# Attention layer with int8 feed-forward on one core: new step orders, a second projection bank at the start, warm-up matmuls, and attention sums that leave PSUM by ScalarE

## What was changed

1. All five step lists but SP's are written in another order.
2. `WARM = 26` matmuls of `ones` by `ones` (one row, 128 columns) into `mix_ps` stand at the head of TensorE's stream, ahead of the wait for the weights. Nothing reads their result.
3. `HEAD_TILES = (1, 2, 3)`: the projections of tiles 1 to 3 go into `dense_ps`.
4. For tiles 0 to 12, N is split. n u (ScalarE) copies the 272 columns of `mix_ps` into `mixs` (fp32, two slots); r u (VectorE) takes the reciprocal of the denominators out of `mixs`; N u (GpSimd) multiplies into `att`. The first W of tiles 1 to 13 waits for the copy instead of the product. Tiles 13 to 15 keep N on VectorE. `rden` has two slots.
5. Branches for further variants (`LINEAR_ACT`, the kinds d and l on ScalarE, `fw_ok`, `qscf`) are added; `LINEAR_ACT` is False and no list names them.

```diff
+LINEAR_ACT = False
+HEAD_TILES = (1, 2, 3, )
+WARM = 26
+NORM_FAST = 13
...
-        P0 P1 P2 T0 T1 F0 F1 F2 F3 F4 T2 F5 F6 G0 F7 F8 F9 P3 F10 F11 F12 P4 S0 S1 F13 F14 F15 P5 S2 F16 F17 T3 F18 S3 F19 F20
+        P0 P1 P2 T0 P3 T1 F0 F1 F2 F3 T2 F4 F5 F6 P4 F7 F8 F9 G0 F10 P5 F11 F12 T3 S0 F13 F14 F15 G1 S1 T4 F16 F17 F18 S2 S3
...
+def in_dense(step):
+    return step[0] in "UMDL" or step[0] == "P" and step[1] in HEAD_TILES
...
-SIDE_USES = [step for step in steps("tensor") if step[0] in "PTG"]
-DENSE_USES = [step for step in steps("tensor") if step[0] in "UMDL"]
+SIDE_USES = [step for step in steps("tensor") if step[0] in "PTG" and not in_dense(step)]
+DENSE_USES = [step for step in steps("tensor") if in_dense(step)]
...
+                elif kind == "N":
+                    pool.wait_ge(den_ok, u + 1)
+                    shares = mixs[:, u % 2, :].rearrange("p (h c) -> p h c", c=VA)
+                    pool.tensor_tensor(att[:, u, :].rearrange("p (h d) -> p h d", d=DH), shares[:, :, 0:DH],
+                                       rden[:, u % 2, :].unsqueeze(2).broadcast_to([128, HEADS, DH]), ALU.mult).then_inc(att_ok, 1)
...
+                elif kind == "n":
+                    act.wait_ge(weighed, LAST_SCORE[u] + 1)
+                    need(act, att_ok, u - 1)
+                    act.activation(mixs[:, u % 2, :], mix_ps[:, 0:HEADS * VA], ACT.Copy).then_inc(mixed_ok, 1)
...
+                elif kind == "r":
+                    dve.wait_ge(mixed_ok, u + 1)
+                    dve.reciprocal(rden[:, u % 2, :], mixs[:, u % 2, :].rearrange("p (h c) -> p h c", c=VA)[:, :, DH])\
+                        .then_inc(den_ok, 1)
...
             pe.wait_ge(ones_set, 1)
+            for _ in range(WARM):
+                pe.matmul(mix_ps[:, 0:128], ones[:, :], ones[:, :], start=True, stop=True)
             pe.wait_ge(weights_in, 16 * 2)
...
                     if u == FIRST_SCORE[tile]:
-                        need(pe, att_ok, tile)
+                        if tile <= NORM_FAST:
+                            need(pe, mixed_ok, tile)
+                        else:
+                            need(pe, att_ok, tile)
```

More of the change, by code:

```diff
@@ L103 @@
+        W154 S157 W155 D6 S158 S159 W156 L6 W157 W158 W159 D7 U8 M8 L7 D8 L8
     """,
     "scalar": """
[L105 to L108, removed]
@@ L207, in build @@
         prob = sb("prob", [128, PROB_RING, 512], bf16)
-        rden = sb("rden", [128, HEADS], fp32)
+        rden = sb("rden", [128, 2, HEADS], fp32)
         att = sb("att", [128, ALL, HID], bf16)
@@ L226, in build @@
         qsc = sb("qsc", [128, ALL], bf16)
+        qscf = sb("qscf", [128, ALL], fp32)
+        mixs = sb("mixs", [128, 2, HEADS * VA], fp32)
         qrec = sb("qrec", [128, ALL], fp32)
@@ L274, in dense_at, with project_bank @@
             return DENSE_USES.index((kind, p))
+        def project_bank(u):
+            if u in HEAD_TILES:
+                return dense_ps, dense_full, dense_free, dense_at("P", u)
+            return side_ps, side_full, side_free, side_at("P", u)
         def tiles_of(p):
@@ L418, in _ @@
                 elif kind == "p":
-                    act.wait_ge(side_full, side_at("P", u) + 1)
-                    act.activation(qkv[:, u, :, 0:VAT + DH], side_ps[:, 0:PC].rearrange("p (g c) -> p g c", g=GROUPS),
-                                   ACT.Copy).then_inc(side_free, 1)
+                    bank, filled, freed, uses = project_bank(u)
+                    act.wait_ge(filled, uses + 1)
+                    act.activation(qkv[:, u, :, 0:VAT + DH], bank[:, 0:PC].rearrange("p (g c) -> p g c", g=GROUPS),
+                                   ACT.Copy).then_inc(freed, 1)
                 elif kind == "t":
@@ L541, in _ @@
                     dve.wait_ge(qsc_ok, done)
+                    if LINEAR_ACT and u not in FAST:
+                        dve.tensor_copy(qscf[:, part], qsc[:, part])
                     dve.reciprocal(qrec[:, part], qsc[:, part]).then_inc(qrec_ok, len(ms))
@@ L632, in _ @@
                         pe.wait_ge(xt_in[(0, 2, TILES).index(u)], 16)
-                    pe.matmul(side_ps[:, 0:PC], ones[:, :], bqkv[:, :], start=True, stop=False)
+                    bank, filled, _, _ = project_bank(u)
+                    pe.matmul(bank[:, 0:PC], ones[:, :], bqkv[:, :], start=True, stop=False)
                     for c in range(KC):
-                        mm = pe.matmul(side_ps[:, 0:PC], xt[:, c, TOK * u:TOK * (u + 1)], wqkv[:, c, :],
+                        mm = pe.matmul(bank[:, 0:PC], xt[:, c, TOK * u:TOK * (u + 1)], wqkv[:, c, :],
                                        start=False, stop=c == KC - 1)
-                    mm.then_inc(side_full, 1)
+                    mm.then_inc(filled, 1)
                 elif kind == "T":
```

108 lines of the change are left out of this document (67 added, 41 removed).

## The computation

```python
q = rope((x @ Wq + bq).reshape(b, t, 16, 16)); k = rope((x @ Wk + bk).reshape(b, t, 4, 16)); v = (x @ Wv + bv).reshape(b, t, 4, 16)
attn = where(causal, einsum('bikgd,bjkd->bkgij', qg, k) * 0.25, finfo.min)
out = einsum('bkgij,bjkd->bikgd', softmax(attn), v).reshape(b, t, 256) @ Wo
x = layernorm(x + out)
q8, in_scale = per_token_quant_int8(x)          # absmax / 127, round, clip
ffn = (q8 @ weight.T) * in_scale * w_scale + bias   # to float16
return layernorm(x + ffn)
```

## Where the time went without the edit

| | |
|---|---|
| median of 3 runs | 174.61 us (174.49 to 174.62) |
| the profiled execution | 174.22 us |
| its span, first to last instruction | 172.3 us |
| TensorE matmuls busy | 147.3 us (85%) in 1552 |
| TensorE weight loads busy | 87.3 us (51%) |
| VectorE busy | 140.8 us (82%) |
| ScalarE busy | 123.0 us (71%) |
| GpSimd busy | 85.7 us (50%) |

### One profiled run, no edit

One profiled execution on the slowest core, in us unless ns is written; L12 is line 12 of the kernel. 1 busy time (PEld: TensorE's weight loads), 2 busy tenths in 40 slices (PEclk: granted clock), 3 DMA queues, 4 the chain that ended last, 5 costly groups with the idle time before them and its releaser, 6 DMA issues. The chain is left out here.

```text
span 172.3 us, 4469 instructions
## 1 busy us (share of the span) xinstructions
PE 147.3 (85%) x1552; PEld 87.3 (51%) x1552; DVE 140.8 (82%) x345; ACT 123.0 (71%) x231; POOL 85.7 (50%) x191
## 2 busy tenths in 40 slices
PE   1768999999999999999999989999999988893330
PEld 0154464565665556656676456655666554551100
DVE  3408789898899599899899789989999997787582
ACT  3244577887797879898988776989878898993000
POOL 1051794224078868213899996032488504465111
PEclk9999999999999999999999999999999999997555
DMA  5986000000000001000000101000001200001101
GB/s 138 259 142 186 2 5 0 4 4 0 10 4 0 6 0 65 1 6 1 2 8 0 56 12 59 8 0 8 0 2 47 80 4 2 2 4 61 61 0 61
DMA packets 5463, 5.63 MB, mean 33 GB/s; under 512 B 1217, under 2 KB 4674, under 8 KB 5442
## 3 DMA queue, kind: packets, MB, share of 16 engines
q1 hardware_dynamic: 5298, 5.16, 10.9%
q10 hardware_dynamic: 144, 0.20, 0.4%
HBM read 3.12 MB, written 2.10 MB: 30 GB/s over the span
## 5 line engine op out<-in xcount | busy, mean ns | idle before, releaser
L415 ACT ACTIVATE prob<-score_ps 128x512 bf16<-128x512 f32 x160 | 89.6, 600 | 16.8 <-PE score_ps L616 8.2
L507 DVE TENSOR_REDUCE nmax<-front_ps 128x1 f32<-128x320 f32 (+21 forms) x137 | 87.6, 680 | 13.2 <-PE front_ps L660 12.3
L612 PE MATMUL score_ps<-qkA 128*128 128x512 bf16 x160 | 57.9, 379 | 0.9 <-ACT prob L415 0.5
L658 PE MATMUL front_ps<-qkA 128*128 128x384 bf16 (+9 forms) x176 | 50.6, 334 | 1.7 <-DVE nmax L507 1.4
L627 PEld LDWEIGHTS mix_ps<-qkv,prob 128*128 128x128 bf16 x640 | 26.1, 96 | 14.3 <-ACT prob L415 3.5
L660 PE MATMUL front_ps<-tab 128*128 128x32 bf16 (+2 forms) x176 | 32.3, 187 | 0.0
L627 PE MATMUL mix_ps<-qkv,prob 128*128 128x17 bf16 x640 | 30.2, 171 | 1.3 <-ACT prob L415 1.2
L658 PEld LDWEIGHTS front_ps<-qkA 128*128 128x128 bf16 x176 | 17.2, 98 | 16.6 <-issue 6.8
L616 PE MATMUL score_ps<-tab 128*128 128x512 bf16 x64 | 24.2, 378 | 0.0
L424 ACT ACTIVATE qkA<-side_ps 128x1024 bf16<-128x1024 bf16 x16 | 16.4, 1024 | 5.5 <-PE side_ps L649 5.3
L354 POOL TENSOR_TENSOR rot<-qkv,tab 128x320 bf16<-128x320 bf16 x14 | 10.4, 745 | 18.6 <-ACT qkv L420 18.6
(11 more groups left out here) (61 smaller groups left out, 175.6 us busy)
## 6 DMA issues: line engine op xcount, KB each, us to landing
out<-fo SPq DMA_DIRECT2D x7, 256.0 KB, 2.2
xt<-in_xT SPq DMA_DIRECT2D x1, 768.0 KB, 6.3
qkA<-peakT SPq DMA_DIRECT2D x32, 4.0 KB
xt<-in_xT SPq DMA_DIRECT2D x2, 128.0 KB, 3.0
bfc<-in_bias SPq DMA_DIRECT2D x2, 128.0 KB, 7.4
out<-fo SPq DMA_DIRECT2D x2, 128.0 KB, 1.7
tab<-in_table SPq DMA_DIRECT2D x1, 232.0 KB, 3.1
wqkv<-in_wqkv_in ACTq DMA_DIRECT2D x1, 192.0 KB
```

The costliest lines, as they stand in the source:

```text
L415: act.activation(prob[:, u % PROB_RING, :].rearrange("p (h t c) -> p t h c", h=GH, c=SUB), score_ps[u % SCORE_RING][:, :].rearrange("p (t ...
L507: dve.tensor_reduce(to, src, AX.X, ALU.max, negate=True).then_inc(max_ok, 1)
L612: mm = pe.matmul(score_ps[u % SCORE_RING][:, :].rearrange("p (t c) -> p t c", c=TOK), qkA[:, n, GH + g, TOK * j:TOK * (j + 1)], qkA[:, n, ...
L658: pe.matmul(bank, qkA[:, n, t, TOK * i:TOK * (i + 1)], qkA[:, n, GH + g:GH + g + fit, 0:wide], start=True, stop=False)
```

## A guess before measuring

TensorE's written stream was taken as what VectorE and ScalarE mostly wait for. From 174.22 us, minus 2.4 (start), 3.3 (middle) and 0.2 (end), came 168.3; 0.4 more for the median made 168.7, range 164.8 to 172.5.

## On the chip

Faster: a run takes 4.9% less time than it did.

The changed kernel takes **166.12 us** (median of 4 runs, 165.54 to 166.60) against 174.62 us (174.49 to 174.66): a ratio of 0.951, 95% interval 0.947 to 0.955. The forecast was 168.7, range 164.8 to 172.5; the gain is 8.5 us where 5.9 were forecast. The profiled execution took 166.55 us, its span 164.8 (before 174.22 and 172.3).

The account below looks back on a forecast made before the run.

Parts of the forecast that it names:

- VectorE is the bound: Rival: all 6.2 us of VectorE's freed time comes through, giving 165.8 us; chance 0.20.
- only the start: Rival: warm-ups do not raise the pace and the middle gives its low end, 1.0 us: 172.1 us; chance 0.22.
- Head bank: Start: second bank for tiles 1 to 3 and warm-ups bring the first maximum 2.4 us earlier, ends 1.5 and 2.9.
- half pace: Start, TensorE at the 1.2 GHz level: two savings of 0.8 less 0.15 for a late first projection, 1.5 us.
- behind the run from 11.30 on: Start: TensorE's unbroken run before its pace rose at 13.96; a like rise behind the warm-ups would make 2.9 us.
- Attention sums, durations: Tiles 0 to 12: copies 0.40, reciprocals 0.20, products 0.64 us; VectorE gets 6.2 back, ScalarE 5.2 more, GpSimd 8.3.
- What of the 6.2 us reaches the end?: Middle: of VectorE's freed time 1.0 to 6.2 us shortens the kernel; 3.3 taken, new step order included.
- Slower: VectorE stands at the new reciprocals: Rival: each reciprocal waits 1.0 us for ScalarE's copy, 13 times, giving 179.0 us; chance 0.09.
- The new step order: Middle: counted inside the 3.3 us, since only it lets the fronts use VectorE's freed time.
- The end: Last normalization: a root put ahead of a scaling gains up to 1.3 us, moved steps may cost that; 0.2 taken.

Follow-up runs that it names:

- experiment 3: Changed kernel with all sixteen normalizations back on VectorE out of PSUM, at the places of the new reciprocals; lists, bank and warm-ups kept: 172.47 us, ratio 0.987.
- experiment 4: Changed kernel with ScalarE's copy kept but the product on VectorE out of SBUF, right behind the reciprocal, instead of on GpSimd: 170.03 us, ratio 0.974.
- experiment 8: Changed kernel with each of the 13 reciprocals on VectorE done twice, the first into a scratch tile: 166.03 us, ratio 0.952.
- experiment 9: Changed kernel with each of the 13 copies on ScalarE done twice, the first into a scratch tile: 168.14 us, ratio 0.964.
- experiment 12: Changed kernel with the layer norm of group 5 (tiles 10 and 11) moved from ScalarE to VectorE: 168.06 us, ratio 0.963.
- experiment 5: Changed kernel with the step lists of before and all normalizations on VectorE, keeping the second bank and one-row warm-ups: 173.10 us, ratio 0.992.
- Experiment 10: Changed kernel with warm-up matmuls of 128 rows instead of one: median 166.24 us, ratio 0.948, two executions at 164.13 and 164.48.
- experiment 7: Experiment 6 with the product on VectorE out of SBUF, right behind its reciprocal, instead of on GpSimd: 180.94 us, ratio 1.036.
- experiment 6: Changed kernel with the step lists of before, no second bank and no warm-ups, so only the new attention sums for tiles 0 to 12: 186.86 us, ratio 1.070.
- experiment 11: Changed kernel with the 128-row warm-ups and eight more of them behind the projection of tile 1: median 166.12 us, ratio 0.951.

## Afterwards

### Why the prediction was right, and where its terms were not

The sign and the range held, and so did the main mechanism, VectorE's time coming back to TensorE. Part of the nearness is luck: the sum gave 168.3 for a profiled execution, which took 166.55; the start gave 1.4 us less than taken, the middle 2.3 more and the end 0.8 more, and these errors cancel in part. The range, 164.8 to 172.5, also took in the rivals "VectorE is the bound" and "only the start", so the time alone does not choose among them; the experiments do. By its steps:

**Head bank** (2.4 taken, ends 1.5 and 2.9; measured 1.0 in the changed kernel's profiled execution, 1.3 to 1.5 in those of experiments 3, 4, 8, 9 and 12, whose start is the same, and 1.4 without warm-ups). The chain of copies was read rightly: the "half pace" sum, 0.8 + 0.8 - 0.15, comes within 0.2 of experiment 5; what is missing is P1, 1.2 us behind P0 where 1.0 was taken. What failed is the premise that the pace rises behind the warm-ups as it did "behind the run from 11.30 on". That run was of 128 rows, the warm-ups of one. Experiment 10 differs in the rows (its warm-ups also start 0.14 us later, behind a second memset), and in its profiled execution the pace did rise, at 4.22 us. P0 was 0.43 us late, not 0.15, in the changed kernel's profiled execution, but only 0.1 in the five others. So the late P0 of that execution, not the bank, accounts for most of the difference between 1.0 and 1.3.

**Attention sums, durations.** Copies 0.403 us (0.40 taken), products 0.620 (0.64), reciprocals 0.240 (0.20): the last is as long out of SBUF as out of PSUM (0.251), so its neighbour was the row of its size, not the one of its source. VectorE's busy time fell by 6.1 (6.2 taken); ScalarE's rose by 2.2, not 5, partly since a copy begins before its neighbour has ended. On GpSimd the product out of SBUF takes 0.620 us, on VectorE 0.460 in the mean and 0.426 in the median (experiment 4): 1.3 to 1.5 times. The Trainium skill ("GPSIMD Engine Reference", 4.1) has two-input forms at about twice, more than this trace shows. The prediction left that difference out by GpSimd's idle half, and no wait for the products shows.

**"What of the 6.2 us reaches the end?"** This is the term that failed: 3.3 was taken as the middle of 1.0 and 6.2, and 5.6 came in the middle, 6.3 by experiment 3. Its size had two sources, and the prediction counted one. VectorE's time gave 3.9 (experiment 4), near what was taken, though 3.3 was no more than the middle of two ends. The other 2.4 us is the bank: reciprocal and product held `mix_ps` where one copy now holds it, and in the new lists TensorE would wait 3.2 us for that (experiment 3). The prediction noted that the first W waits for the copy and put no price on it, since in the kernel before no weighted sum waited for `att`; with the new lists there is such a wait. What in the lists makes it was not tested; in the old ones there was none to remove.

**The rivals.** "VectorE is the bound" came out nearest in time, 165.8 against 166.12, but by other parts: less at the start, the bank beside VectorE's time, more at the end. The Trainium skill ("Perfetto Trace Analysis", Identifying the Most-Contended Engine) leaves matmul busy time out and so puts VectorE ahead. With VectorE as busy as before (140.6 us, experiment 4, in the new lists) the runs agree: those 5.9 us cost 3.9. For the changed kernel they do not: by that rule VectorE still leads (134.7 us against weight loads of 90.0), yet 1 to 2 us more on it cost nothing (experiment 8), while TensorE holds 77% of the chain. "Only the start" is refuted by experiment 3. "Slower: VectorE stands at the new reciprocals" did not happen, 0.2 us in all, but the wait is real: experiment 7, in the old lists, has it at 0.54 us in the mean and loses 6.3 us. By the traces, what keeps it away is where the new lists have the copies and the reciprocals (not tested by itself): there the copies end 0.03 to 0.83 us ahead of their reciprocals, where in experiment 7 eleven of thirteen reciprocals start 0.03 us behind their copy. It is not simply that the reciprocals stand later: the first is two maxima later than before, the second four earlier.

**The new step order**, "included" in the middle's 3.3: alone it gives 173.10 - 172.47 = 0.6 us (experiments 5 and 3), no more than the end's gain. The parts do not add up: sums alone +12.2 in these places, lists with bank and warm-ups -2.1, together -8.5. The lists were worth having because of the sums, and the sums because of the lists. How much better the sums would do in the old lists at other places was not tried.

**The end** (0.2 taken, ends 1.3 on both sides; measured 1.0). The root put ahead of the scaling gave 0.85 of the 1.27 us there were, and left 0.42 where 0.3 had been named. The steps behind the last normalization cost little: the transposition of `att` waits 0.54 us for d7, and from the normalization to it it takes 0.96 us where it took 0.85. (d7 is not moved behind, as the prediction has it; it stood there before, only later.) That the last stretch is 0.3 us shorter all the same (12.05 against 12.35) comes with the clock: from the projection's first matmul to the statistics it takes 0.54 us at the full level, where it took 0.86 at half. That gain was not in the forecast.

### What to carry to other kernels

Where several engines run in written order, what work moved off a busy engine is worth depends on its place in the list of each engine that it now passes through: the same thirteen steps gave 6.3 us in one set of lists and lost 12.2 in another. Ask of a step out of PSUM not only whose time it takes but how long it holds its bank, and who would come next. To see whether an engine is the bound, double one small instruction on it, price the addition from start to start and not by its interval, and look whether it holds a bank longer, as the doubled copies did.

### What was not expected of the hardware

- **The clock falls behind a stall.** While TensorE stood 5.7 us in experiment 6 its granted clock fell to half, the level of 1.2 GHz, at 107.41 us by the trace's clock records, and stayed there until 114.24, 3.8 us beyond the stall's end. After the stall of 1.8 us in experiment 12 it was at half from 135.49 to 138.90. The windows, of the first and then the second (columns as in the earlier trace rows):

```profile
110.00:114.00 4.00, 3.31 (x20) 2.34 (x22) 1.25 (x2) 1.95 (x3) 0.89 (x2) 0.50 0.00 0
114.00:118.00 4.00, 4.00 (x48) 2.60 (x46) 3.05 (x9) 2.29 (x4) 1.45 (x5) 0.97 0.00 0
```

```profile
136.00:140.00 4.00, 3.89 (x43) 2.37 (x42) 1.62 (x7) 2.68 (x7) 1.83 (x4) 0.64 0.01 2
140.00:144.00 4.00, 3.80 (x45) 2.39 (x45) 3.42 (x12) 3.74 (x8) 0.00 (x0) 1.00 0.00 0
```

  Some of each loss may therefore be the clock's; how much was not measured. In experiment 6 it is at most half of the 3.8 us behind the stall, 1.9 us, an estimate from the two levels.
- **The early rise is not certain.** With the same program, warm-ups of 128 rows gave two groups of executions some 2 us apart (experiments 10 and 11); of each, one of the shorter executions was profiled. What decides between them stays open.
- **Neighbours overlap.** A reciprocal of 0.24 us and the next one start 0.16 us apart (experiment 8), two copies of 0.42 us 0.28 us apart (experiment 9).
